# A Mamba scan and a routed feed-forward layer on one core: expert outputs written to three planes and summed by VectorE

### What does this kernel compute?

```
x = x + scan_layer(layernorm(x))          # selective scan over each sequence
x = x + moe(layernorm(x))                 # 8 experts, 2 of them per token
```

```
probs = softmax(h @ router.T); take the two largest, scaled to sum 1
each expert keeps its 640 heaviest tokens; weights of what is kept are scaled to sum 1 again
expert_out[e] = (pre * silu(gate)) @ post  # on the 640 rows gathered for expert e
out[token]  += weight * expert_out[e][slot]   # for each kept (token, expert)
```

### Which lines change?

All eight experts scatter without adding, into three planes: experts 0 to 6 into the first two as before, expert 7 into the third. The addresses of unused slots lie beyond the three planes. The planes are cleared one at a time during the scan chunks. After the last rows are stored, SP loads x back from `out` into `xt`. SP loads planes 0 and 1 when experts 4 to 6 have landed, the third plane in four pieces when expert 7 has landed; VectorE adds x, plane 0 and plane 1, then piece by piece the third plane; SP stores each piece into `out`. `SUM_AT`, `combine` and the order among adding scatters are gone. In expert 0, the table of expert 3 moves ahead of down tiles 2 and 3 on TensorE, and its `gather_rows` ahead of `tokens_low(1)` on VectorE.

```diff
 @blk.sync
-            nc.sync.dma_start(planes[0:2 * T, :].rearrange("(p j) d -> p j d", p=P),
-                              zero[:].rearrange("p (o d) -> p o d", o=1).to_broadcast([P, 2 * NT, D])).then_inc(s_cleared, 16)
+            def clear(k):
+                nc.sync.dma_start(planes[k * T:(k + 1) * T, :].rearrange("(p j) d -> p j d", p=P),
+                                  zero[:].rearrange("p (o d) -> p o d", o=1).to_broadcast([P, NT, D])).then_inc(s_cleared, 16)
             for c in range(NC):
                 if c + 1 < NC:
                     stack_parts(c + 1)
+                    clear(c)
...
+            sp.wait_ge(s_out_stored, 16 * NC)
+            sp.wait_ge(s_rows_stored, 16 * NC)
+            nc.sync.dma_start(xt_flat, out_flat).then_inc(s_base_loaded, 16)
...
-            for b in range(LEAD):
-                sp.wait_ge(s_scattered[b], landed((PLAIN - 1 - b) // LEAD * LEAD + b))
+            for e in range(E - 1 - LEAD, E - 1):
+                sp.wait_ge(s_scattered[e % LEAD], landed(e))
             for k, to in enumerate((bbc, cbc)):
                 nc.sync.dma_start(to[:], planes[k * T:(k + 1) * T, :].rearrange("(p j) d -> p (j d)", p=P)
-                                  ).then_inc(s_planes_loaded, 16)
...
+                                  ).then_inc(s_plane_loaded[k], 16)
+            sp.wait_ge(s_scattered[(E - 1) % LEAD], landed(E - 1))
+            last_plane = planes[(PLANES - 1) * T:PLANES * T, :].rearrange("(p j) d -> p (j d)", p=P)
+            for k in range(PIECES):
+                nc.sync.dma_start(piece(xn_flat, k), piece(last_plane, k)).then_inc(s_last_plane_loaded[k], 16)
+            for k in range(PIECES):
+                sp.wait_ge(s_summed_up, 3 + k)
+                nc.sync.dma_start(piece(out_flat, k), piece(bbc, k)).then_inc(s_result_stored, 16)
+            sp.wait_ge(s_result_stored, 16 * PIECES)
 @blk.vector
-                    if (e, un) == SUM_AT:
-                        dve.wait_ge(s_planes_loaded, 32)
-                        v.tensor_tensor(bbc[:], bbc[:], cbc[:], ALU.add).then_inc(s_planes_summed, 1)
...
+                if e == 0:
+                    gather_rows(new)
                 if e + 1 < E:
                     tokens_low(e + 1, 1 - b)
...
-                if new < E:
+                if e and new < E:
                     gather_rows(new)
...
+            dve.wait_ge(s_base_loaded, 16)
+            dve.wait_ge(s_plane_loaded[0], 16)
+            v.tensor_tensor(bbc[:], bbc[:], xt_flat, ALU.add).then_inc(s_summed_up, 1)
+            dve.wait_ge(s_plane_loaded[1], 16)
+            dve.wait_ge(s_summed_up, 1)
+            v.tensor_tensor(bbc[:], bbc[:], cbc[:], ALU.add).then_inc(s_summed_up, 1)
+            dve.wait_ge(s_summed_up, 2)
+            for k in range(PIECES):
+                dve.wait_ge(s_last_plane_loaded[k], 16)
+                v.tensor_tensor(piece(bbc, k), piece(bbc, k), piece(xn_flat, k), ALU.add).then_inc(s_summed_up, 1)
 @blk.gpsimd
-                    if q == 0 and e == PLAIN + 1:
-                        pool.wait_ge(s_combined, 16)
-                    elif q == 0 and e > PLAIN:
-                        pool.wait_ge(s_scattered[(e - 1) % LEAD], landed(e - 1))
-                    g.indirect_dma_start(out=out, out_offset=bass.IndirectOffsetOnAxis(ap=sid[:, b, q:q + 1], axis=0),
-                                         in_=ye[:, b, q, :], in_offset=None, compute_op=ALU.add
-                                         ).then_inc(s_scattered[b], 16)
+                    g.indirect_dma_start(out=planes, out_offset=bass.IndirectOffsetOnAxis(ap=sid[:, b, q:q + 1], axis=0),
+                                         in_=ye[:, b, q, :], in_offset=None).then_inc(s_scattered[b], 16)
 @blk.tensor
                 down(e, b, range(0, 2))
                 turn(e + 1)
+                if e == 0:
+                    table(e + LEAD)
                 down(e, b, range(2, 4))
-                if e + LEAD < E:
+                if 0 < e < E - LEAD:
                     table(e + LEAD)
```

More of the change, by code:

```diff
@@ L39 @@
 QUAD = 32
-PLAIN = 5
-SUM_AT = (6, 5)
+PLANES = 3
+PIECES = 4
 RANK = 64
@@ L326, in build @@
         s_cleared = sem("s_cleared")
-        s_planes_loaded = sem("s_planes_loaded")
-        s_planes_summed = sem("s_planes_summed")
-        s_combined = sem("s_combined")
+        s_base_loaded = sem("s_base_loaded")
+        s_plane_loaded = [sem(f"s_plane_loaded{k}") for k in range(PLANES - 1)]
+        s_last_plane_loaded = [sem(f"s_last_plane_loaded{k}") for k in range(PIECES)]
+        s_summed_up = sem("s_summed_up")
+        s_result_stored = sem("s_result_stored")
         s_x = [sem(f"s_x_chunk{c}") for c in range(NC)]
@@ L338, in build @@
         xv = x.rearrange("(c j p) d -> c p j d", j=TPC, p=P)
-        outv = out[0:T, :].rearrange("(c j p) d -> c p j d", j=TPC, p=P)
+        outv = out.rearrange("(c j p) d -> c p j d", j=TPC, p=P)
         rowv = rows.rearrange("(c j p) d -> c p j d", j=TPC, p=P)
@@ L368, in above_zero, with piece @@
             return not isinstance(value, int) or value > 0
+        xt_flat, xn_flat = (a[:].rearrange("p j d -> p (j d)") for a in (xt, xn))
+        out_flat = out.rearrange("(p j) d -> p (j d)", p=P)
+        def piece(a, k):
+            return a[:, k * (T // PIECES):(k + 1) * (T // PIECES)]
         def landed(e):
@@ L777, in gather_rows @@
                 ch.link(v.tensor_tensor(token[:, b, :], tab[:, b, 0:NQ], tab[:, b, NQ:2 * NQ], ALU.add))
[L778 to L782, removed]
+                ch.link(v.tensor_scalar(pid[:], token[:, b, :], -1.0, 0.0, ALU.add, ALU.max))
+                v.tensor_scalar(gid[:, b, :], pid[:], T - 1, None, ALU.bitwise_and).then_inc(s_gather_ids, 1)
             def scatter_rows(e):
@@ L1247, in scatters @@
                     pool.wait_ge(s_weighed, NQ * e + q + 1)
[L1248 to L1252, removed]
-                    if q == 0 and e == PLAIN + 1:
-                        pool.wait_ge(s_combined, 16)
-                    elif q == 0 and e > PLAIN:
-                        pool.wait_ge(s_scattered[(e - 1) % LEAD], landed(e - 1))
-                    g.indirect_dma_start(out=out, out_offset=bass.IndirectOffsetOnAxis(ap=sid[:, b, q:q + 1], axis=0),
-                                         in_=ye[:, b, q, :], in_offset=None, compute_op=ALU.add
-                                         ).then_inc(s_scattered[b], 16)
-            def combine():
-                pool.wait_ge(s_planes_summed, 1)
-                pool.wait_ge(s_scattered[PLAIN % LEAD], landed(PLAIN))
-                g.indirect_dma_start(out=out[0:T, :].rearrange("(p j) d -> p (j d)", p=P),
-                                     out_offset=bass.IndirectOffsetOnAxis(ap=every[:], axis=0),
-                                     in_=bbc[:], in_offset=None, compute_op=ALU.add).then_inc(s_combined, 16)
+                    g.indirect_dma_start(out=planes, out_offset=bass.IndirectOffsetOnAxis(ap=sid[:, b, q:q + 1], axis=0),
+                                         in_=ye[:, b, q, :], in_offset=None).then_inc(s_scattered[b], 16)
             pool.wait_ge(s_rows_stored, 16 * NC)
-            pool.wait_ge(s_out_stored, 16 * (NC + 1))
             for e in range(LEAD):
                 gathers(e)
-            pool.wait_ge(s_cleared, 16)
+            pool.wait_ge(s_cleared, 16 * PLANES)
             for e in range(E):
@@ L1278, in _ @@
                 scatters(e)
-                if e == PLAIN:
-                    combine()
         @blk.tensor
@@ L1658 @@
     ap = {k: nc.dram_tensor("in_" + k, a.shape, mybir.dt.from_np(a.dtype), kind="ExternalInput").ap() for k, a in arrays.items()}
-    out = nc.dram_tensor("out", [T + CAP, D], F32, kind="ExternalOutput").ap()
+    out = nc.dram_tensor("out", [T, D], F32, kind="ExternalOutput").ap()
     rows = nc.dram_tensor("rows", [T, D], F32, kind="Internal").ap()
-    planes = nc.dram_tensor("planes", [2 * T + PLAIN * CAP, D], F32, kind="Internal").ap()
+    planes = nc.dram_tensor("planes", [PLANES * T + E * CAP, D], F32, kind="Internal").ap()
     build(nc, ap["x"], ap["wx"], ap["wdt"], ap["small"], ap["w1"], ap["wg"], ap["w2"], ap["consts"],
@@ L1664 @@
     r = run_bass_kernel_spmd(nc, [{"in_" + k: a for k, a in arrays.items()}], core_ids=[0])
-    return r.results[0]["out"][:T].reshape(BATCH, SEQ, D)
+    return r.results[0]["out"].reshape(BATCH, SEQ, D)
```

31 lines of the change are left out of this document (11 added, 20 removed).

### Where does the old version spend its time?

One profiled execution on the slowest core, in us unless ns is written; L12 is line 12 of the kernel. 1 busy time (PEld: TensorE's weight loads), 2 busy tenths in 40 slices (PEclk: granted clock), 3 DMA queues, 4 the chain that ended last, 5 costly groups with the idle time before them and its releaser, 6 DMA issues.

```text
span 296.0 us, 4427 instructions
## 1 busy us (share of the span) xinstructions
PE 238.8 (81%) x1467; PEld 166.1 (56%) x1467; DVE 226.4 (76%) x558; ACT 126.0 (43%) x270; POOL 205.0 (69%) x176
## 2 busy tenths in 40 slices
PE   8996989878877877979369889999999999289300
PEld 5642323323323332326257789999999999288300
DVE  4999999999999999999788876888878654344000
ACT  4674448447745553520300233553736446215100
POOL 2499999987998778992003774777777777526580
PEclk9998999999999999799969999999999999779855
DMA  7089720241024100111300224241433425872241
GB/s 219 32 228 317 212 70 2 71 106 38 0 71 106 39 0 0 35 35 34 110 1 12 53 55 123 67 161 57 151 104 112 151 54 143 250 127 34 27 35 9
DMA packets 22359, 25.55 MB, mean 86 GB/s; under 512 B 2672, under 2 KB 15664, under 8 KB 21952
## 3 DMA queue, kind: packets, MB, share of 16 engines
q1 hardware_dynamic: 17440, 18.77, 21.2%
q0 software_dynamic: 4384, 6.30, 11.2%
q10 hardware_dynamic: 512, 0.19, 0.3%
HBM read 12.86 MB, written 8.19 MB: 71 GB/s over the span
## 4 chain that ended last, share of the span: by engine, by line
PE 33%; DVE 25%; issue 16%; POOL 14%; DMA 6%; ACT 2%; POOLq 1%; DVEq 0%; ACTq 0%; SPq 0%
PE psum L1579 10%; DVE ring L534 9%; DVE ring L543 7%; PE psum L1558 5%; PE psum L1560 5%; PE psum L1559 5%; POOL ring L1199 4%; DMA cbc<-planes 3%; POOL out L1258 2%; PE psum L1327 2%; DVE ring L760 2%; PE psum L1537 2%; POOL ring L1239 2%; POOL xn L1139 2%; DMA wdt_s<-in_wdt 2%
## 5 line engine op out<-in xcount | busy, mean ns | idle before, releaser
L1199 POOL TENSOR_TENSOR ring<-ring,cbc 128x1024 f32<-128x1024 f32 x31 | 73.4, 2373 | 9.6 <-DVE ring L543 9.0
L543 DVE TENSOR_TENSOR_SCAN ring<-psum,ring 128x1024 f32<-128x1024 f32 x32 | 72.6, 2270 | 0.0
L1239 POOL DMA_INDIRECT ring<-rows,gid x40 | 38.6, 966 | 34.0 <-DVE gid L780 19.9
L1353 PE MATMUL psum<-stack,sel_r 128*128 128x512 f32 x116 | 46.1, 477 | 14.5 <-DVE ring L543 12.2
L956 ACT ACTIVATE psum<-psum,nega 128x510 f32<-128x510 f32 x64 | 39.5, 655 | 42.7 <-PE psum L1353 41.6
L825 DVE TENSOR_TENSOR ring<-psum,ring 128x320 f32<-128x320 f32 x64 | 31.3, 491 | 23.9 <-ACT ring L1073 19.1
L1073 ACT ACTIVATE ring<-psum 128x320 f32<-128x320 f32 x64 | 28.0, 438 | 49.6 <-PE psum L1560 49.6
L1353 PEld LDWEIGHTS psum<-stack,sel_r 128*128 128x128 f32 x116 | 19.6, 192 | 51.5 <-DVE ring L543 36.3
L1579 PE MATMUL psum<-w_s,ring 128*128 128x128 f32 x320 | 41.2, 283 | 7.2 <-DVE ring L825 7.2
L1579 PEld LDWEIGHTS psum<-w_s,ring 128*128 128x128 f32 x320 | 38.9, 197 | 7.9 <-DVE ring L825 7.7
L1558 PE MATMUL psum<-parts,win_p 128*128 128x320 f32 x128 | 40.9, 319 | 2.1 <-DVE parts L801 2.1
(11 more groups left out here) (176 smaller groups left out, 301.0 us busy)
## 6 DMA issues: line engine op xcount, KB each, us to landing
stack<-parts SPq DMA_DIRECT2D x16, 256.0 KB, 3.7
win_s<-in_wg SPq DMA_DIRECT2D x8, 256.0 KB, 3.3
win_s<-in_w SPq DMA_DIRECT2D x8, 256.0 KB, 3.6
w_s<-in_w SPq DMA_DIRECT2D x8, 256.0 KB, 3.5
planes<-zero SPq DMA_DIRECT2D x1, 2048.0 KB, 10.7
xt<-in_x SPq DMA_DIRECT2D x4, 256.0 KB, 4.4
out<-xt SPq DMA_DIRECT2D x4, 256.0 KB, 3.2
rows<-xn SPq DMA_DIRECT2D x4, 256.0 KB, 2.4
```

What stands on the lines that cost most here:

```text
L543: v.tensor_tensor_scan(hh[:, s].rearrange("p a b -> p (a b)"), decays(c, vv), uu[:, s].rearrange("p a b -> p (a b)"), 0.0, ALU.mult, ALU.a ...
L1199: g.tensor_tensor(hc[:, s], hh[:, s], cb, ALU.mult).then_inc(s_product, 1)
L1239: g.indirect_dma_start(out=gx[:, b, q, :], out_offset=None, in_=rows, in_offset=bass.IndirectOffsetOnAxis(ap=gid[:, b, q:q + 1], axis=0)). ...
L1353: return mm(to, sel, stack[:, grp // 8, kind, c % 2 * CH:(c % 2 + 1) * CH], start=True, stop=True)
```

### How long did it take before?

| what | busy us | share of the span |
|---|---|---|
| PE (matmuls) | 238.8 | 81% |
| DVE | 226.4 | 76% |
| POOL | 205.0 | 69% |
| ACT | 126.0 | 43% |

### What did the forecast say?

TensorE bounds the expert stage, with one hole in expert 6; then POOL's scatters and DRAIN set the end. Terms -6.93, -9.05 and +4.27 sum to -11.7: 298.06 - 11.7 + 0.30 = 286.6 us, range 284.1 to 289.7.

### Faster or slower?

Change in run time: -3.7%.

The changed kernel takes 287.24 us (median of 4 runs, 286.51 to 287.71) against 298.28 of the kernel before (4 runs, 297.62 to 298.49): a ratio of 0.963, 95% interval 0.960 to 0.966. That is 11.0 us less; the forecast was 286.6, within 284.1 to 289.7. The profiled execution took 287.6, its span is 285.8.

The account below looks back on a forecast made before the run.

Parts of the forecast that it names:

- The hole: TensorE idling in expert 6 behind VectorE's sum of two planes; it goes, 7.63 us sooner at expert 7's first matmul.
- The reorder: Expert 0: TensorE waits for VectorE's columns and the last down tile is later; +0.7 us, nothing given back.
- The plain scatters: POOL, experts 6 and 7: 0.97 us each, 1.27 apart; issue 0.16 after weighing; last one starts at 271.5.
- The last scatter beside the loads: Expert 7's last scatter lands beside plane 0 and 1 loads: 2.83 alone, +1.0 taken, at 275.4.
- The last plane: The end: four piece loads from 275.5 take 5.2, last add 0.6, store 2.4, done at 283.9.
- the closing: After the last store, SyncE passes its last wait and the engines meet: 0.4 us.
- The high end of the range: 289.7 us, from the lock's +1.8 and slower last loads at +1.3.
- The long adds: VectorE adds planes 0 and 1, 2.29 us each, covered by the last plane's round trip.
- The DRAIN: POOL's closing DRAIN ends at 279.2 (from last issue) or 280.3 (from landing), both before the last store at 283.9.
- The lock rival: VectorE's first long add starts first and holds up expert 7's last scatter: +1.8, 288.4 us; chance 0.18.
- The other rivals: DRAIN with own length, 289.1 (0.05); hole stays in expert 6, 294.2 (0.05); TensorE's clock drops after expert 0's pause, 299.3 (0.04).

Follow-up runs that it names:

- before_no_sum: The kernel before without VectorE's sum of the two planes in expert 6 and without the combining DMA; 290.27 us.
- old_order: The changed kernel with expert 0 in the order of the kernel before; 285.96 us.
- its repeat: The changed kernel measured once more, no edit; 286.71 us, 0.960 of the kernel before.
- held_adds: The changed kernel with VectorE's first long add held until POOL has issued its last scatter; 286.21 us.
- two_queues8: two_queues with the last plane in eight pieces instead of four; 286.11 us.
- two_queues: The changed kernel with expert 0's order of before, and the last plane's pieces 1 and 3 loaded and stored from ScalarE's queue; 285.56 us.
- one_piece: The changed kernel with the last plane loaded, added and stored in one piece instead of four; 289.52 us.
- no_tail: The changed kernel without the last plane's loads, adds and stores; 282.57 us.

### Why the forecast held, and which of its terms were mis-sized

The median came 0.6 above the forecast, the profiled execution 1.2 above its sum (287.6 against 286.36), the span 1.5 above (285.8 against 284.3). The 1.5 is made of 0.99 up to expert 7's first matmul, nearly all of it there before expert 0 began, 0.40 to the last scatter and 0.11 behind it:

| step | predicted | measured | miss |
|---|---|---|---|
| first matmul of expert 0 | 166.93, unchanged | 167.81 | +0.88 |
| reorder in expert 0 | +0.7 | 6.14 instead of 5.42: +0.72 | 0.0 |
| the hole, a turn of | 3.25 | 3.26 | 0.0 |
| first matmul of expert 7 | 256.91 | 257.90 | +0.99 |
| from there to the last scatter's start | 14.63 | 272.93 - 257.90 = 15.03 | +0.40 |
| from the last scatter's start to the end | 12.76 | 12.87 | +0.11 |

*The hole.* Right in cause and size: a turn of 3.26, and in before_no_sum 7.61 us at expert 7's first matmul, against 7.63.

*The reorder.* Right in cause and size, by the row with the wait on VectorE and by old_order. That it gives nothing back was right as well.

*The start of expert 0.* Not in the sum, and no part of the change's work. It lies anywhere from 166.6 to 168.2 in the profiles of these kernels, and the rows show what sets most of it: the granted clock at the end of the scan layer. The last four matmuls of the scan, first in the kernel before, then in the changed one:

```profile
132.69 1.04 PE L1393 MATMUL psum<-ring,cst 128*32 128x512 f32 x2 [0.19 <-POOL ring L1229]
133.93 1.04 PE L1393 MATMUL psum<-ring,cst 128*32 128x512 f32 x2 [0.20 <-POOL ring L1229]
```

```profile
132.89 3.16 PE L1396 MATMUL psum<-ring,cst 128*32 128x512 f32 x4 [0.19 <-POOL ring L1254]
```

In the kernel before the clock was 1.00 from 133 to 136 us and these matmuls waited for POOL; in the changed one it was 0.56, most of the stretch at the lower of its two levels, and they ended 1.08 later (136.05 against 134.97). Of 13 profiles four have this stretch of 3.15 or 3.16 us (clock 0.53 to 0.61): the changed kernel, its repeat, held_adds and before_no_sum, and in these four expert 0 begins at 167.7 to 168.2. In the other nine it begins at 166.6 to 167.3; in one of them, two_queues8, the clock fell a microsecond sooner, and the matmuls still ended at 135.1. The clears aren't the cause: before_no_sum clears at the old place and is late, old_order clears where the changed kernel does and is early (166.76). Why the clock falls there in some executions stays open; TensorE had waited 1.54 us for POOL just before in the one and 1.76 in the other. A single profile carries such a draw of a microsecond or so into any sum made on it.

*The plain scatters.* 0.97 us each and 1.27 apart, as forecast. The step that failed is POOL's start: I took 0.16 from the end of the weighing to the issue for a price of the release. It was none: that scatter (275.90) stood 0.30 behind the end of the one before it (274.04 + 1.56), as all do in a train, and 0.16 was what the weighing had left of the 0.30. POOL stood idle for 1.23 us here, and then it took 267.83 - (266.71 + 0.36) = 0.76; for expert 6's first scatter it was 260.53 - 259.78 = 0.75. So the first scatter of expert 7, with four more behind it, set the last one, and not its tile 2. The weighing that this rests on, in the changed kernel, and the chain of the kernel before, which had the same price (an issue gap of 0.71 between a landing and the scatter that waited for it) and which I passed over:

```profile
266.71 0.62 ACT L1129 ACTIVATE ring<-psum,kw 128x128 f32<-128x128 f32 x2
```

```profile
275.90 3.40 DMA out<-ring,sid
...
279.37 0.71 issue
280.08 1.55 POOL out L1258
```

That idleness alone has this price isn't shown. The combine, too, came after 3.09 us of idling, but only 0.28 after the add that it waited for (259.22 against 256.65 + 2.29), and the gathers of the changed kernel at 173.87 and 196.09 came 0.26 and 0.27 after their indices. What sets these apart from the scatters stays open.

*The last scatter beside the loads.* Taken as +1.0 over 2.83, measured 3.58 in all, 3.86 forecast; against 2.24 alone it is +1.3. Its base was too high and its addition too low. It landed 0.4 after the second load, at 276.51 against 268.33 + 7.8 = 276.13; in two_queues (274.44 against 266.35 + 7.6 = 273.95) and five more kernels the gap is 0.3 to 0.5. So it goes with the end of the loads.

*The last plane.* The last piece was there 282.00 - 276.52 = 5.48 after the first issue (5.2 forecast), its add took 0.69 (0.6), the last store, issued at 282.7, had landed at 285.0 (2.3, against 2.4). The 1 MB load was a fair neighbour for the last of four pieces: one_piece's takes 4.82. The landing, 0.28 sooner than forecast, and the slower pieces offset each other; the closing took 0.8 (285.0 to 285.8) instead of 0.4. That this stretch is right to 0.11 is in part such offsetting. The high end of the range took slower loads at +1.3, although the bound of 7.97 would give 2.8; the loads did not test it.

*The long adds.* Covered, as forecast: 1.27 us of waiting remained behind them. The first of the loads of their planes went out 2.33 after (6,4)'s start, sooner than the 2.89 of the chain.

*The DRAIN.* Off the path, as forecast, and a remainder of the issues: in five profiles it ends 6.57 to 6.70 us after the end of the last scatter's issue (before 6.70, after 6.64, the repeat 6.63 although its scatter took 3.06, before_no_sum 6.57, no_tail 6.60), whether the landing lies 4.86 ahead (before) or 4.03 (after). My second way of reckoning it, from the landing, isn't what it follows.

*The lock rival.* The mechanism was right, as was its decision by which starts first; its price was not. I had +1.8, and the repeat shows 0.9: the scatter's issue takes 2.1 longer (3.06 against 0.97), but it lands only 0.75 later after its start (4.33 against 3.58), as both loads were in by then. It landed 1.27 after the end of its issue, as the scatter without loads did (2.24 - 0.97), so the two delays don't add up. A chance of 0.18 fits one of the seven profiles in which it could happen, but not for the reason given: the two starts lie 0.07 to 0.27 apart in these seven, not 0.6, because the scatter came later (the misses above).

*The other rivals.* The clock stayed at 1.00 in the stage behind the pause, no hole returned, and the DRAIN had no length of its own.

*The noise.* The prediction took 0.2% (0.6 us) as what the runs can tell apart. Six runs of the changed kernel spread over 2.1 us, and seven of the kernel before over 2.0.

### What carries over to other kernels?

Before a gap is taken for the price of a release, see whether it is the spacing of a train: the first scatter behind POOL's idle time came 0.75 us after its tile was weighed, not 0.16, and it moved the whole train. A sum made on a single profile inherits the draw of that profile, here of the clock at the end of the scan; the turn, the reorder and the tail, each read between two marks, were right to about 0.1 us where absolute times were off by 1. A move in the order of work that was made for an engine with slack should be tried undone by itself: here it cost 0.7 us inside a change that earns 11.

### What did the runs show of the hardware that I had not expected?

A scatter's issue on POOL that starts 0.07 us after a VectorE add of two SBUF inputs takes 3.06 us; one that starts 0.08 us before it (two_queues: 270.94 and 271.02) takes 0.96. POOL's closing DRAIN ends about 6.6 us after the last indirect issue in five profiles, so the kernel before, whose last work is an indirect scatter, paid 4.86 us behind its landing; the changed one uses that time for a load, adds and stores.
